# A four-layer gated cross-attention and mixture network on one core: first attention in one pass, spikes counted by thresholds, second experts' work dealt out anew

## The chip, the cores and the metric

The kernel runs on one NeuronCore of a Trainium2 chip. The time is that of the device in microseconds (us); the kernel before has a median of 1668.02 us over 3 runs (1667.48 to 1670.16).

## The reference, cut to what matters

x has 32 x 128 rows of 128 (32 tiles of 128 x 128), ctx 32 x 77 rows of 128. Eight blocks follow each other, each of the form x = x + tanh(gate) * block(layernorm(x)): attention 0, spiking feed-forward, attention 1, mixture 1, attention 2, mixture 2, attention 3, mixture 3. Those that the change touches:

```python
# attention 0, per tile; q = layernorm(x), c = ctx
attn = leaky_relu(c @ q.T, 0.1)                       # 77 x 128
attn = attn / (sqrt(sum(attn**2, over queries) + 1e-8) + 1e-8)
a = softmax(attn.T * 9)                               # over the 77 context rows
cat = concat([q, a @ c])
h, g = tanh(cat @ W_lin + b_lin), sigmoid(cat @ W_gate + b_gate)
out = q * g + h * (1 - g)
# spiking feed-forward
y = relu(q @ W_fc.T)**2 @ W_proj.T
mem = 0
for _ in range(5):
    mem = 0.9 * mem + y - (mem > 1); spikes += (mem > 1)
out = spikes / 5
# mixture 2: 8 experts, the 2 best of each token; even experts gelu, odd silu
h = x @ W1[e] + b1[e]; y = act(h) @ W2[e] + b2[e]
```

## The kernel before, in words

P is 128, S is 77, D is 128, NT is 32 tiles, E is 8 experts. `build` (line 2467) runs the blocks one after the other, each a set of instruction streams, one an engine, with a barrier of all engines behind it. Ahead of most blocks `rstd_block` (line 182) turns the statistics of x into a scale and shift a row, with 8 idle matmuls on TensorE.

**Attention 0** (`l0_attention`, line 255) has three such parts. `l0_scores` makes for every tile the normalized x twice on VectorE (line 225, into a buffer of two and into a store of all tiles), turns it on TensorE (L313), copies it twice on ScalarE (L328, L329), multiplies it with the turned context (L318), takes a tenth on ScalarE (L333), the larger of both on VectorE (L303), and the sum of squares on ScalarE (L337, two instructions). `l0_norms` turns the 32 sums into scales, all at once. `l0_mix` then goes over the tiles again: ScalarE squares and sums the context rows for attention 2 (L407), takes the exponential (L411) and copies (L414, L418); TensorE makes numerator, denominator and the two halves of the 256 wide gate product (L441, L442, L446, L435); VectorE adds the bias (L465), scales and adds (L474), takes a reciprocal (L482) and makes the blend in three steps (L461, L468, L478), the sum into x (L243), and the statistics of the new x (L250, L251). ScalarE's tanh is two instructions of 128 columns (L422, L423). Loops run four tiles a round, with a software pipeline: an engine's work on tile n of one stage stands beside tile n+1 of the stage before. Buffers are mostly two deep, guarded by counting semaphores.

**Feed-forward 0** (`l0_feed_forward`) goes over 16 pairs of tiles: normalized x on VectorE (L225), turned on TensorE (L617), copied on ScalarE (L641), four 256 wide products a pair (L610), relu on ScalarE (L637), square on GpSimd (L655), the second product (L626), then on ScalarE five multiples of y (L646), on VectorE eight steps of spikes and memories and one compare (L541, L545, L555), and on TensorE the sum of the five spike planes by products with an identity (L603), added into x (L575), and two statistics (L590).

**Mixture 2.** Tokens are sorted to 71 tiles of 128 rows of one expert each; `route_top2` (line 1545) is a chain of VectorE operations that picks experts, `build_index` makes the row lists, `run_experts` (line 2107; mixture 1 uses it too, with another branch) does the work. For a tile n: GpSimd gathers the rows (L2147); SyncE loads the expert's up weights with its biases beside them (L2174; a row is 512 + 4 + 128 floats); TensorE turns the rows (L2200) and multiplies (L2208, four chunks, each two instructions and two weight loads); VectorE adds the bias (L2259, from PSUM into hid); ScalarE halves the bias columns (L2230), copies the turned rows (L2235), and makes gelu and tanh of hid (L2244, L2246, 512 columns each); VectorE makes rise (L2268, two inputs in SBUF); hT, the sum of first and rise, is made in two parts, 384 columns on GpSimd (L2161) and 128 on VectorE (L2276); TensorE multiplies with the down weights (L2220, again four chunks of two); VectorE adds the down bias as it reads the result out of PSUM (L2288); SyncE stores it (L2178). GpSimd's stream is in this order: wait for rise of tile n, add, gather tile n+8. TensorE's stream in step t is turn t, up product t-1, down product t-4.

## Time and profile before

| | |
|---|---|
| median of 3 runs | 1668.02 us |
| the profiled execution | 1673.9 us |
| its span in the profile | 1672.1 us, mean TensorE clock 0.848 |
| TensorE matmuls busy | 1299.5 us, 78% |
| VectorE / ScalarE / GpSimd busy | 977.1 / 701.3 / 644.1 us |
| DMA | 102.98 MB, mean 62 GB/s |

The span is the time from the first to the last instruction; the execution has 1.8 us around it. The shares of busy time are averages over eight blocks with different limits, so the blocks have to be read one by one. Durations of one instruction overlap with the next one's on the same engine: the distance of two starts, where nothing is waited for, is shorter than the duration by 0.1 us or so. "Clock" is the share of full speed that was granted to TensorE.

### The profile page before, as it was taken

How to read it: one execution, taken by the hardware profiler on the slowest of the kernel's cores; microseconds unless marked ns; L12 is line 12 of the kernel's file. 1: busy time of each engine (PE TensorE's matmuls, PEld its weight loads, DVE VectorE, ACT ScalarE, POOL GpSimd, SP SyncE). 2: the span in 40 equal slices, each digit the busy share in tenths (PEclk: the TensorE clock that was granted, in tenths of full speed). 3: DMA queues.
4: the chain of work that ended last, by engine and by line, in shares of the span. 5: the costliest groups of instructions: out<-in, count | busy, mean ns of one | idle time of the engine just before them, and what ended most of it. 6: DMA issues, size and time to landing. Idle time of an engine off the chain costs nothing. (4 is left out here: it accounts for less than half of the span.)

```text
span 1672.1 us, 44433 instructions
## 1 busy us (share of the span) xinstructions
PE 1299.5 (78%) x15072; PEld 1022.5 (61%) x15072; DVE 977.1 (58%) x2958; ACT 701.3 (42%) x2047; POOL 644.1 (39%) x849
## 2 busy tenths in 40 slices
PE   4686868999982899598883688856999999953564
PEld 2465756777761798387762588843666667743332
DVE  6696993545457243476658699964344444567421
ACT  4663534555524333244434566632333333334321
POOL 0001321111103553565502799947444442100486
PEclk9978977999975899698976799975788888975798
DMA  3103000000010787111101566621000000050132
GB/s 94 24 17 106 22 2 10 9 8 6 4 52 5 213 248 200 47 47 41 37 21 32 150 192 189 193 68 40 18 19 19 17 16 9 3 176 4 29 43 34
DMA packets 106156, 102.98 MB, mean 62 GB/s; under 512 B 35696, under 2 KB 81584, under 8 KB 105232
## 3 DMA queue, kind: packets, MB, share of 16 engines
q1 hardware_dynamic: 91728, 78.91, 16.2%
q0 software_dynamic: 14272, 22.04, 6.4%
q8 instruction: 92, 1.51, 0.4%
q14 instruction: 64, 0.52, 0.1%
HBM read 79.71 MB, written 19.92 MB: 60 GB/s over the span
## 5 line engine op out<-in xcount | busy, mean ns | idle before, releaser
L962 DVE TENSOR_REDUCE a_nmax<-a_pS 128x8 f32<-128x616 f32 x128 | 102.2, 798 | 164.6 <-PE a_pS L806 157.6
L929 ACT ACTIVATE a_exT<-a_pST 77x2048 f32<-77x2048 f32 x64 | 119.9, 1873 | 81.5 <-PE a_pST L835 81.5
L983 DVE RECIPROCAL a_over<-a_pO 128x128 f32<-128x128 f32 x64 | 61.3, 958 | 124.9 <-issue 45.3
L791 POOL TENSOR_TENSOR a_kS<-a_kT,a_quad 128x308 f32<-128x308 f32 x64 | 44.8, 700 | 194.1 <-ACT a_xT L915 182.3
L830 PE MATMUL a_pST<-a_qT,a_kS 32*77 32x128 f32 x2048 | 118.7, 303 | 0.0
L835 PE MATMUL a_pST<-a_nT,a_pick_s 32*77 32x128 f32 x2048 | 113.5, 294 | 0.0
L806 PE MATMUL a_pS<-a_kS,a_qT 32*128 32x308 f32 x512 | 107.7, 499 | 5.7 <-POOL a_kS L791 3.9
L2268 DVE SCALAR_TENSOR_TENSOR m2e_rise<-m2e_second,m_parity,m2e_hid 128x512 f32<-128x512 f32 x71 | 100.6, 1417 | 0.0
L2220 PE MATMUL m2e_pY<-g_down,m2e_hT 128*128 x568 | 83.1, 290 | 18.8 <-issue 16.3
L2147 POOL DMA_INDIRECT m2e_xg<-rows,m_index x71 | 85.7, 1207 | 14.9 <-issue 14.7
L849 PE MATMUL a_pO<-a_exT,a_own 77*32 77x128 f32 x2048 | 82.6, 278 | 9.9 <-issue 9.3
L2220 PEld LDWEIGHTS m2e_pY<-g_down,m2e_hT 128*128 128x128 f32 x568 | 70.1, 194 | 31.2 <-issue 31.1
L2208 PE MATMUL m1e_pU<-m1e_xT,m1e_w_up 128*128 128x128 f32 x568 | 80.0, 285 | 9.1 <-issue 3.2
L2147 POOL DMA_INDIRECT m1e_xg<-rows,m_index x71 | 67.2, 947 | 48.8 <-PE m1e_pX L2200 31.7
L830 PEld LDWEIGHTS a_pST<-a_qT,a_kS 32*77 32x77 f32 x2048 | 77.1, 161 | 12.7 <-issue 12.0
L655 POOL TENSOR_TENSOR f_sq<-f_act 128x1024 f32<-128x1024 f32 x16 | 32.5, 2034 | 133.7 <-ACT f_act L637 93.8
L2208 PEld LDWEIGHTS m1e_pU<-m1e_xT,m1e_w_up 128*128 128x128 f32 x568 | 71.8, 198 | 14.7 <-issue 14.6
L835 PEld LDWEIGHTS a_pST<-a_nT,a_pick_s 32*77 32x77 f32 x2048 | 79.8, 161 | 0.0
L2208 PE MATMUL m2e_pU<-m2e_xT,m2e_w_up 128*128 128x128 f32 x568 | 77.3, 280 | 2.3 <-issue 2.0
L2161 POOL TENSOR_TENSOR m2e_hT<-m2e_first,m2e_rise 128x384 f32<-128x384 f32 x71 | 71.8, 1011 | 13.1 <-DVE m2e_rise L2268 12.0
L2244 ACT ACTIVATE m2e_first<-m2e_hid,m_parity 128x512 f32<-128x512 f32 x71 | 51.3, 722 | 55.5 <-DVE m2e_hid L2259 54.7
L849 PE MATMUL a_pO<-a_exT,a_vS 77*32 77x128 f32 x2048 | 71.2, 278 | 2.6 <-DVE a_oT L989 2.1
(521 smaller groups left out, 3619.3 us busy)
## 6 DMA issues: line engine op xcount, KB each, us to landing
m2e_w_up<-in_up SPq DMA_DIRECT2D x71, 322.0 KB
m1e_w_up<-in_up SPq DMA_DIRECT2D x71, 256.0 KB
results<-m1e_y SPq DMA_DIRECT2D x71, 64.0 KB
results<-m2e_y SPq DMA_DIRECT2D x71, 64.0 KB
a_ctxT<-in_ctxT SPq DMA_DIRECT2D x64, 38.5 KB, 1.8
g_x<-in_x SPq DMA_DIRECT2D x2, 1024.0 KB, 6.5
g_down_swiglu<-in_down SPq DMA_DIRECT2D x2, 1024.0 KB, 8.1
g_down<-in_down SPq DMA_DIRECT2D x1, 2048.0 KB, 9.1
```

The lines of the kernel that those rows point to most:

```text
L806: pe.matmul(pS[:, i, 0:J * S], group(qT, r)[:, c.v, :], group(kS, r)[:, c.v, :, :].rearrange("p j s -> p (j s)"), start=True, stop=True).t ...
L830: pe.matmul(pST[0:S, q, j * T:(j + 1) * T], group(kS, q)[:, d.v, j, :], group(qT, q)[:, d.v, :], start=True, stop=False)
L835: mm = pe.matmul(pST[0:S, q, j * T:(j + 1) * T], group(pick_s, q)[:, j, :], group(nT, q)[:, d.two, :], start=False, stop=True)
L849: mm = pe.matmul(group(pO, q)[:, part], of[:, q * QUAD + j * 32:q * QUAD + (j + 1) * 32], exT[:, e.two, h * T:(h + 1) * T], start=(j == 0) ...
L929: act.activation(exT[:, d.two, :].rearrange("s (q x) -> s q x", q=G), pST[0:S, :, :], ACT.Exp, scale=float(W) ** -0.5).then_inc(exped, 1)
L962: return dve.tensor_reduce(to, pS[:, :, 0:J * S].rearrange("p q (j s) -> p q j s", s=S), AX.X, ALU.max, negate=True).then_inc(maxed, 1)
L983: dve.reciprocal(over[:, :], pO[:, TOTAL]).then_inc(divided, 1)
L2147: pool.indirect_dma_start(xg[:, n % AHEAD, :], None, rows, bass.IndirectOffsetOnAxis(ap=index[:, n:n + 1], axis=0)).then_inc(xg_in[n % AHE ...
L2161: pool.tensor_tensor(hT[:, n % DEEP, 0:SHARE], first[:, n % DEEP, 0:SHARE], rise[:, n % DEEP, 0:SHARE], ALU.add).then_inc(shared, 1)
L2208: mm = pe.matmul(pU[n % 2][:, c * P:(c + 1) * P], w_up[:, n % KEPT, c * P:(c + 1) * P], xT[:, n % 2, :], start=True, stop=True)
L2220: mm = pe.matmul(pY[n % DEEP][:, 0:D], hT[:, n % DEEP, c * P:(c + 1) * P], mix.w_down[:, bass.ds(e * FH + c * D, D)], start=(c == 0), stop ...
L2268: dve.scalar_tensor_tensor(rise[:, n % DEEP, :], second[:, n % DEEP, :], parity[:, 1, n:n + 1], hid[:, n % DEEP, :], ALU.add, ALU.mult).th ...
```

## The change

It has four parts.

1. **Attention 0 in one pass.** The context rows are loaded once, into a tensor that stays (`g.ctx_rows`), by four DMAs in the first block, ahead of the weights of attention 0; the second reading of the context in `l0_mix` is gone. One loop over t = 0..39, written out, has all stages. A tile's stages stand at distances TURN 1, SCORE 2, WEIGH 5, JOIN 6, MIX 7, ADD 8. TensorE does in step t: turn t-1, score t-2, both gate products t-6, denominator and numerator t-5. ScalarE: tanh t-7 (one instruction of 256 columns; the half is in the weights now), copy t-1, exponential t-5, tenth t-2, square sum t-3, normalized x of tile t (new there, from VectorE), copy of the numerator t-5. GpSimd and VectorE as shown below. The norms are made on GpSimd for two tiles at a time, by two additions and two powers. PSUM banks of the turn and the score are single now.

2. **Spikes by thresholds.** The count of spikes depends on y alone and rises with it, so five constants (`spike_bars`, worked out on the host) replace the recurrence; VectorE compares five times, from PSUM. Normalized x moves to ScalarE. The five multiples on ScalarE and the identity products on TensorE go. TensorE's order in step t is: up product t-2, turn t-1, second product t-3.

3. **The context's sums of squares** (32 x two ScalarE instructions) move from the mix pass to `route_top2` of mixture 1, behind the exponential.

4. **Experts of mixture 2.** The down bias is a product of a row of ones with the expert's bias row; ScalarE copies the result out of PSUM; hT is one VectorE operation; GpSimd only gathers; the halving is gone, and a third parity row (one more small VectorE operation in each routing) holds the half. The weight row is 512 + 4 floats, and up weights are loaded six tiles ahead instead of three.

GpSimd and VectorE in attention 0:

```diff
+            for t in range(SCORE, NT + MIX):
+                k = t - MIX
+                if 0 <= k < NT:
+                    pool.wait_ge(tanhed, k + 1)
+                    if k >= 2:
+                        pool.wait_ge(blended, k - 1)
+                    pool.tensor_tensor(apart[:, k % 2, :], xn[:, k % XS, :], h[:, k % 2, 0:D], ALU.subtract
+                                       ).then_inc(parted, 1)
+                    if k >= 2:
+                        pool.wait_ge(mixed, k - 1)
+                    pool.tensor_tensor(both[:, k % 2, :], xn[:, k % XS, :], h[:, k % 2, 0:D], ALU.add
+                                       ).then_inc(united, 1)
+                n = t - SCORE - 1
+                if 0 <= n < NT and n % 2:
+                    pair = n // 2
+                    v, r = norm[:, n - 1:n + 1], nine[:, n - 1:n + 1]
+                    pool.wait_ge(squared, n + 1)
+                    pool.tensor_tensor(v, v, consts[:, 0:1].broadcast_to([S, 2]), ALU.add).then_inc(rooted, 1)
+                    pool.wait_ge(rooted, pair * ROOT + 1)
+                    pool.tensor_tensor(v, v, consts[:, 1:2].broadcast_to([S, 2]), ALU.pow).then_inc(rooted, 1)
+                    pool.wait_ge(rooted, pair * ROOT + 2)
+                    pool.tensor_tensor(v, v, consts[:, 2:3].broadcast_to([S, 2]), ALU.add).then_inc(rooted, 1)
+                    pool.wait_ge(rooted, pair * ROOT + 3)
+                    pool.tensor_tensor(r, v, consts[:, 3:4].broadcast_to([S, 2]), ALU.pow).then_inc(rooted, 1)
+                if 0 <= k < NT:
+                    pool.wait_ge(blended, k + 1)
+                    pool.wait_ge(united, k + 1)
+                    if k >= 2:
+                        pool.wait_ge(added, k - 1)
+                    pool.tensor_tensor(mix[:, k % 2, :], blend[:, k % 2, :], both[:, k % 2, :], ALU.add
+                                       ).then_inc(mixed, 1)
...
+            for t in range(SCORE, NT + ADD):
+                l, n, k, j, s = t - SCORE, t - WEIGH, t - MIX, t - JOIN, t - ADD
+                if s >= 0:
+                    dve.wait_ge(mixed, s + 1)
+                    dve.scalar_tensor_tensor(g.x[:, s, :], mix[:, s % 2, :], half_gate[:, 0:1], g.x[:, s, :], ALU.mult,
+                                             ALU.add).then_inc(added, 1)
+                if l < NT:
+                    dve.wait_ge(taken, l + 1)
+                    if l >= AS:
+                        dve.wait_ge(exped, l - AS + 1)
+                    dve.tensor_tensor(attn[:, l % AS, :], pS[0:S, 0:T], tenth[:, l % 2, :], ALU.max
+                                      ).then_inc(leaked, 1)
+                if 0 <= j < NT:
+                    dve.wait_ge(begun, j + 1)
+                    if j >= 2:
+                        dve.wait_ge(summed, j - 1)
+                    dve.tensor_tensor(za[:, j % 2, :], pA[j % 2][:, 0:N2], g.b_l0[:, :], ALU.add).then_inc(based, 1)
+                if 0 <= k < NT:
+                    dve.wait_ge(parted, k + 1)
+                    if k >= 2:
+                        dve.wait_ge(mixed, k - 1)
+                    dve.tensor_tensor(blend[:, k % 2, :], h[:, k % 2, D:N2], apart[:, k % 2, :], ALU.mult
+                                      ).then_inc(blended, 1)
+                if 0 <= j < NT:
+                    dve.wait_ge(joined, j + 1)
+                    dve.wait_ge(inverted, j + 1)
+                    dve.wait_ge(based, j + 1)
+                    if j >= 2:
+                        dve.wait_ge(tanhed, j - 1)
+                    dve.scalar_tensor_tensor(z[:, j % 2, :], pB[j % 2][:, 0:N2], rden[:, j:j + 1], za[:, j % 2, :],
+                                             ALU.mult, ALU.add).then_inc(summed, 1)
+                if 0 <= n < NT:
+                    dve.wait_ge(num_copied, n + 1)
+                    dve.reciprocal(rden[:, n:n + 1], pN[n % 2][:, DEN]).then_inc(inverted, 1)
+                if s >= 0:
+                    dve.wait_ge(added, s + 1)
+                    dve.bn_stats(g.bn6[:, s, :], g.x[:, s, :])
+SPIKES, DECAY = 5, 0.9
```

The thresholds in the feed-forward:

```diff
+            def above(n, k):
+                y, to = pY[n % 3][:, 0:T2], count[:, n % 2, k, :]
+                if k == 0:
+                    return dve.tensor_scalar(to, y, BARS[k], None, ALU.is_gt)
+                return dve.scalar_tensor_tensor(to, y, BARS[k], count[:, n % 2, k - 1, :], ALU.is_gt, ALU.add)
+            for t in range(UNITS + 2):
+                a, b, s = t, t - 1, t - 2
+                for i in range(FIRST):
+                    if a < UNITS:
+                        if i == 0:
+                            dve.wait_ge(projected, a + 1)
+                        else:
+                            dve.wait_ge(early, a * FIRST + i)
+                        above(a, i).then_inc(early, 1)
+                    if 0 <= b < UNITS:
+                        if i == 0:
+                            dve.wait_ge(early, b * FIRST + FIRST)
+                        else:
+                            dve.wait_ge(late, b * LATE + i)
+                        if i < LATE:
+                            above(b, FIRST + i).then_inc(late, 1)
+                        else:
+                            dve.scalar_tensor_tensor(both(g.x, b), count[:, b % 2, SPIKES - 1, :], fifth[:, 0:1],
+                                                     both(g.x, b), ALU.mult, ALU.add).then_inc(added, 1)
+                if s >= 0:
+                    dve.wait_ge(added, s + 1)
+                    for i in range(2):
+                        dve.bn_stats(g.bn6[:, 2 * s + i, :], g.x[:, 2 * s + i, :])
```

The experts:

```diff
-        w_free, u_free = (y_made, biased) if gelu else (upped, gated)
+        w_free, u_free = (biased, biased) if gelu else (upped, gated)
...
-                    gather(n)
-                return
-            for n in range(AHEAD):
+            for n in range(N):
                 gather(n)
-            for n in range(N):
-                pool.wait_ge(risen, n + 1)
-                if n >= DEEP:
-                    pool.wait_ge(downed, n - DEEP + 1)
-                pool.tensor_tensor(hT[:, n % DEEP, 0:SHARE], first[:, n % DEEP, 0:SHARE],
-                                   rise[:, n % DEEP, 0:SHARE], ALU.add).then_inc(shared, 1)
-                if n + AHEAD < N:
-                    gather(n + AHEAD)
 
...
-            early = KEPT - DOWN - 1 if gelu else KEPT - UP
+            early = KEPT - UP - 1 if gelu else KEPT - UP
...
                     pe.wait_ge(gated, n + 1)
-                    if gelu:
-                        pe.wait_ge(shared, n + 1)
                     if n >= DEEP:
                         pe.wait_ge(y_made, n - DEEP + 1)
+                    if gelu:
+                        pe.matmul(pY[n % DEEP][:, 0:D], g.ones[0:1, :], mix.b_down[0:1, bass.ds(e * D, D)],
+                                  start=True, stop=False)
                     for c in range(HC):
                         mm = pe.matmul(pY[n % DEEP][:, 0:D], hT[:, n % DEEP, c * P:(c + 1) * P],
-                                       mix.w_down[:, bass.ds(e * FH + c * D, D)], start=(c == 0), stop=(c == HC - 1))
+                                       mix.w_down[:, bass.ds(e * FH + c * D, D)], start=(c == 0 and not gelu),
...
                         act.wait_ge(upped, n + 1)
                         act.activation(first[:, n % DEEP, :], pU[n % 2][:, 0:FH], ACT.Silu).then_inc(acted, 1)
+                n = t - DOWN - 1
+                if gelu and n >= 0:
+                    act.wait_ge(downed, n + 1)
+                    if n >= OUTS:
+                        act.wait_ge(y_out[n % OUTS], n // OUTS * 16)
```

```diff
@@ VectorE
             def gate(n):
...
-                    dve.tensor_tensor(hT[:, n % DEEP, SHARE:], first[:, n % DEEP, SHARE:], rise[:, n % DEEP, SHARE:],
-                                      ALU.add).then_inc(gated, 1)
+                    dve.scalar_tensor_tensor(hT[:, n % DEEP, :], rise[:, n % DEEP, :], 0.5, first[:, n % DEEP, :],
+                                             ALU.mult, ALU.add).then_inc(gated, 1)
...
+            if gelu:
+                for n in range(N + 1):
+                    if n < N:
+                        bias(n)
+                    if n >= 1:
+                        lift(n - 1)
+                        gate(n - 1)
```

## Rows read from the trace of the kernel before

**Rows 1.** The windows view over four stretches: engine busy us (instructions), clock, DMA share.

```profile
20.60:58.70 38.10, 27.81 (x96) 16.96 (x96) 26.33 (x96) 29.28 (x160) 0.00 (x0) 1.00 0.18 33
60.80:144.50 83.70, 61.79 (x257) 48.48 (x258) 70.83 (x290) 49.40 (x226) 0.10 (x1) 0.82 0.06 16
148.40:245.10 96.70, 76.72 (x496) 66.25 (x496) 79.40 (x209) 43.19 (x112) 32.54 (x16) 0.92 0.17 55
932.00:1111.00 179.00, 157.04 (x1206) 143.01 (x1206) 172.63 (x284) 114.24 (x282) 152.40 (x137) 0.98 0.63 177
```

**Rows 2.** Timeline of the mix pass, one unit: start us, us, engine, line.

```profile
113.17 0.42 DVE L465 TENSOR_TENSOR a0b_za<-a0b_pA,g_b_l 128x256 f32<-128x256 f32 x1
...
113.51 0.28 DVE L468 SCALAR_TENSOR_TENSOR a0b_mix<-a0b_h,a0b_mix 128x128 f32<-128x128 f32 x1
113.71 0.48 DVE L474 SCALAR_TENSOR_TENSOR a0b_z<-a0b_pB,a0b_rden,a0b_za 128x256 f32<-128x256 f32 x1
...
114.61 0.46 PE L441 MATMUL a0b_pN<-a0b_ex,a0b_ctxr 77*128 77x128 f32 x2 [0.72 <-DVE a0b_rden L482]
...
115.21 0.39 ACT L411 ACTIVATE a0b_ex<-a_attn,a_nine 77x128 f32 x1
...
115.50 0.28 ACT L414 COPY a0b_xT<-a_xT_all 128x128 f32 x1
115.56 0.59 PE L435 MATMUL a0b_pB<-g_w_l,a0b_numT 128*128 128x256 f32 x2
```

**Rows 3.** Timeline of the score pass, ScalarE: the sum of squares.

```profile
57.07 0.30 ACT L337 ACTIVATE a0s_junk<-a_attn 77x128 f32 x1
...
57.27 0.19 ACT L337 ACTIVATION_READ_ACCUMULATOR a0s_junk<-a_attn  x1
```

**Rows 4.** Timeline of the third cross attention, GpSimd: a chain with a power.

```profile
689.00 0.20 POOL L1117 TENSOR_TENSOR a_moments<-a_moments,a_consts 128x1 f32<-128x1 f32 x1
689.28 0.58 POOL L1119 TENSOR_TENSOR a_scale<-a_moments,a_consts 128x1 f32<-128x1 f32 x1
689.94 0.19 POOL L1121 TENSOR_TENSOR a_scale<-a_moments,a_scale 128x1 f32<-128x1 f32 x1
```

**Rows 5.** Groups of instructions by line, GpSimd: busy us, mean ns.

```profile
L786 POOL TENSOR_TENSOR a_qrow<-a_rotated 128x128 f32<-128x128 f32 x32 | 14.5, 454 | 126.0 <-DVE a_rotated L1002 125.9
```

**Rows 6.** Timeline of the feed-forward, one pair.

```profile
196.45 1.89 PE L610 MATMUL f_pH<-f_xT,g_w_fc 128*128 128x256 f32 x8
...
198.39 0.41 DVE L541 SCALAR_TENSOR_TENSOR f_spike<-f_spike,f_level 128x256 bf16<-128x256 bf16 x1
198.40 1.95 PE L626 MATMUL f_pY<-g_w_proj,f_sq 128*128 128x128 f32 x16
...
199.56 1.51 ACT L646 ACTIVATE f_level<-f_pY 128x256 f32<-128x256 f32 x5
...
200.50 2.12 POOL L655 TENSOR_TENSOR f_sq<-f_act 128x1024 f32<-128x1024 f32 x1 [2.90 <-PE f_pY L626]
```

**Rows 7.** Timeline of the first mixture's routing, ScalarE, with its idle time.

```profile
520.72 0.40 ACT L1725 ACTIVATE m1i_off<-g_up,m1i_col 128x128 f16<-128x128 f16 x1 [17.83 <-DVE m1i_tile L1704]
```

**Rows 8.** The second experts' tile rise: ns min/median/max, first and last start.

```profile
L2268 DVE SCALAR_TENSOR_TENSOR m2e_rise<-m2e_second,m_parity,m2e_hid x71: 733/1501/1585, 937.5 to 1106.3; 128x512 f32<-128x512 f32 x71
...
L2161 POOL TENSOR_TENSOR m2e_hT<-m2e_first,m2e_rise x71: 994/1009/1098, 938.3 to 1107.1; 128x384 f32<-128x384 f32 x71
```

**Rows 9.** Timeline near the end of the second experts, VectorE.

```profile
1096.37 0.68 DVE L2259 SCALAR_TENSOR_TENSOR m2e_hid<-m2e_pU,m2e_w_up 128x512 f32<-128x512 f32 x1
...
1096.97 0.73 DVE L2268 SCALAR_TENSOR_TENSOR m2e_rise<-m2e_second,m_parity,m2e_hid 128x512 f32<-128x512 f32 x1
```

**Rows 10.** Timeline of TensorE's weight loads early in the second experts.

```profile
942.27 0.97 PEld L2220 LDWEIGHTS m2e_pY<-g_down,m2e_hT 128*128 128x128 f32 x8
...
943.27 0.30 PEld L2208 LDWEIGHTS m2e_pU<-m2e_xT,m2e_w_up 128*128 128x128 f32 x2
```

**Rows 11.** Line 972, a two-input VectorE operation beside gathers on GpSimd.

```profile
L972 DVE SCALAR_TENSOR_TENSOR g_x<-a_yg,g_weight,g_x x64: 252/344/376, 1129.6 to 1406.2; 128x128 f32<-128x128 f32 x40, 128x128 f32 x24
```

More of the change, by code:

```diff
@@ L487, in _ @@
-            pipeline(dve, NT, 4, 4, step)
-SPIKES = 5
-DECAY = 0.9
-FREE = [sum(DECAY ** i for i in range(j + 1)) for j in range(SPIKES)]
-def l0_feed_forward(nc, g, io):
-    FC = 512 // P
-    T2 = 2 * T
-    PAIRS = NT // 2
-    XT, HID, SQ, PROJ, LEVEL, EARLY, LATE, ADD = 1, 2, 3, 4, 5, 6, 7, 8
-    def both(tensor, n):
-        return tensor[:, bass.ds(n * 2, 2), :].rearrange("p a d -> p (a d)")
+            dve.tensor_scalar(g.w_l0[:, :, D:N2], g.w_l0[:, :, D:N2], 0.5, None, ALU.mult).then_inc(halved, 1)
@@ new lines, with spike_bars, fired @@
+SPIKES, DECAY = 5, 0.9
+def spike_bars():
+    def fired(y):
+        level, count = np.float32(0), 0
+        for _ in range(SPIKES):
+            level = np.float32(DECAY) * level + y - np.float32(level > 1)
+            count += int(level > 1)
+        return count
+    bars = []
+    for k in range(1, SPIKES + 1):
+        low, high = 0, int(np.float32(4).view(np.int32))
+        while high - low > 1:
+            middle = (low + high) // 2
+            low, high = (low, middle) if fired(np.int32(middle).view(np.float32)) >= k else (middle, high)
+        bars.append(float(np.int32(low).view(np.float32)))
+    return bars
@@ L531, in _ @@
+        @block.gpsimd
+        def _(pool):
+            for n in range(UNITS):
+                pool.wait_ge(relued, n + 1)
+                if n >= 2:
+                    pool.wait_ge(projected, n - 1)
+                pool.tensor_tensor(sq[:, n % 2, :], act1[:, n % 2, :], act1[:, n % 2, :], ALU.mult
+                                   ).then_inc(squared, 1)
         @block.vector
@@ L1653, in _ @@
             act.activation(v, v, ACT.Exp).then_inc(exped, 1)
+            if mix.kind == "softmax_first":
+                for n in range(NT):
+                    if n >= 2:
+                        act.wait_ge(squared, n - 1)
+                    act.activation(junk[:, n % 2, :], g.ctx_rows[:, n, :], ACT.Square,
+                                   accum_out=g.ctx_sum2[:, n:n + 1]).then_inc(squared, 1)
         @block.tensor
@@ L2225, in _ @@
         def _(act):
[L2226 removed]
+            for t in range(N + DOWN + 1):
                 n = t
[L2228 to L2230 removed]
                 if n < N:
```

589 lines of the change are left out of this document (222 added, 367 removed).

## The prediction, made before the changed kernel was run

> **What bounds the kernel now.** I read the kernel by blocks, since its shares are averages. The windows view [rows 1] gives the four stretches that the change touches: score pass 38.1 us, mix pass 83.7 (with the norms between them 123.9, from 20.6 to 144.5), feed-forward 96.7, second experts 179.0. In the mix pass VectorE is the busiest (70.8 of 83.7), and the timeline shows its stream without gaps, while TensorE waits for its reciprocal [rows 2]. In the feed-forward it is VectorE too (79.4 of 96.7, the rest is ramp). In the experts VectorE is busy 172.6 of 179.0, but that hides the cause: rise (L2268) takes 1.50 us at the median and 0.73 at best, and the long ones are those that run beside GpSimd's two-input addition L2161 of 1.01 us [rows 8]. One of the short ones stands at 1096.97 [rows 9]. The 0.77 between is most of GpSimd's 1.01: VectorE stands still while GpSimd adds. A tile takes (1106.3 - 937.5) / 70 = 2.41 us [rows 8].
>
> **Part 1, attention in one pass.** Gone are the second pass over ScalarE's copies, the context squares, the second normalized x and a barrier. The new period must come from the longest loop of waits, not from a sum of one engine. I take distances between starts where nothing is waited for; a hop between engines is 0.04 us (an estimate: GpSimd's chain in rows 4 shows 0.08 between end and start). VectorE alone: sum into x 0.25 (the 0.344 of such an operation [rows 11] less the 0.1 by which successors overlap), maximum 0.20, bias 0.34, blend 0.20, z 0.39, reciprocal 0.1, statistics 0.2 [rows 2]: 1.7 us a tile. TensorE: 115.56 + 0.59 - 114.61 = 1.54 for the four products of today [rows 2] and some 0.3 for turn and score, about 1.8. ScalarE is busy (29.3 + 49.4) / 32 = 2.46 a tile today [rows 1] and loses more than it gets. None of these is the bound. The loop over GpSimd is. Every second step it holds the chain for the norms, and behind that chain, in order, the addition `mix`, on which VectorE's first operation of the next step waits. From z done:
>
> - ScalarE: tanh of 256 columns 0.27 (five operations of 256 in 1.51, the last 0.42 [rows 6]), copy 0.18, exponential 0.29, tenth 0.18 [rows 2], square 0.20 and its read 0.19 [rows 3], with two hops 1.39 us
> - GpSimd: add, power, add, power. Add to power 0.28, power to next 0.66 [rows 4], so 1.88. To 3.27
> - GpSimd: `mix`, as the 0.454 of L786 [rows 5], and a hop. To 3.77
> - `apart` of the next tile starts at once on GpSimd, 0.46. VectorE's sum into x has both inputs in SBUF and waits for it, as rise does for L2161 [rows 8]. To 4.23
> - VectorE: sum 0.25, maximum 0.20, bias 0.34, blend 0.20, z to its end 0.48 [rows 2]. To 5.70
>
> That is two tiles, 2.85 each. The unknown is the power: the rows have one column, the change two. Bounds: two columns cost as one (5.70), or the power's surplus over an addition, 0.38, comes twice in both powers (6.46, 3.23 a tile). I take the first, since an addition of 128 columns costs only 0.26 more than one of one [rows 4, 5]. Below, if no lock hits, 5.24 or 2.62 a tile, or 2.45 if the chain comes early.
> The Trainium skill (SBUF — State Buffer, "Who interferes with whom") says that a VectorE instruction with two SBUF inputs and a GpSimd one that reads SBUF exclude each other for a whole instruction. By that rule a tile takes 2.85, without it 2.62, which is 7 us less over the block.
> Ramp to the first z: five steps of 38.1 / 32 = 1.19 [rows 1], the norms 1.88, then exponential 0.39, numerator 0.46, copy 0.28, product 0.59, z 0.48 [rows 2]: 10.0. Tail 3.0 (tanh, three GpSimd or VectorE steps, sum, statistics, barrier). 10 + 31 x 2.85 + 3 = 101.4. TensorE's clock was 0.82 in the mix pass against 1.00 in the score pass [rows 1]; at the lower of its two levels (1.2 of 2.4 GHz) its tile takes 3.5, above 2.85. If 36% of the time is at that level, 31 x 0.36 x 0.65 = 7 at most; I take 2, as the deep buffers even out. So 103.4 in place of 123.9: **-20.5**.
> Loading the context first puts 1.26 MB and four issues on SyncE's queue ahead of the weights. They have until 20.6 us. Bounds: 0, and 3, if the first turned context waits behind them for a quarter of that megabyte and the issues; I take the middle, **+1.5**.
>
> **Part 2, thresholds.** VectorE's pair becomes five compares and a sum, each as the 0.41 of a 256 wide two-input operation [rows 6], and two statistics of about 0.28 (as an operation of 128 columns in rows 2), at most 3.0 us. TensorE loses the identity products: up product and turn 198.40 - 196.45 = 1.95 [rows 6], second product 16 loads, twice the 0.89 of eight (943.27 - 942.27 less the 0.11 of the turn between [rows 10]), 1.78. Together 3.73, so **TensorE becomes the bound**. GpSimd's square is 2.12 [rows 6], and must end before the second product a step later; relu (1.1, four times the 0.27 of 256 columns) ends 3.0 after the step's start, the square at 5.1, the product comes at 3.73 + 1.95 = 5.7. ScalarE gives up 24 us of multiples and gets 32 normalizations, which I put at 0.5 each (over the 0.39 of the exponential, as they take two operands a row); at 43.2 busy in 96.7 [rows 1] it is far from the bound. Ramp to the first second product 7.0 (normalize, turn, copy, up product 1.89, relu 1.1, square 2.12), then 15 x 3.73 + 1.78 = 57.7, then five dependent compares, sum and statistics 3.3: 68.0 for 96.7, **-28.7**. Bounds: 25 and 31.
>
> **Part 3.** 32 squares with their reads, 0.3 each between starts or a little more [rows 3]: 10 to 13 us of ScalarE, in 17.83 us where it sits idle behind the exponential while VectorE routes [rows 7]. **0**. If the routing were shorter, the rest over 13 us would show. One more parity operation in either routing: **+0.3**.
>
> **Part 4, experts.** GpSimd only gathers, so rise falls to 0.73 and nothing locks VectorE: an operation with two SBUF inputs beside gathers stays at 0.344, at most 0.376 [rows 11]. VectorE: bias 0.60 to the next start, rise 0.78 (hT waits for its end), hT as an operation of the same form and size 0.64: 2.02. TensorE without waits, from the weight loads: down product and turn 1.00, up product 0.89 [rows 10], 1.89. New on it is the bias product, which the trace doesn't show: bounds nothing, and a quarter of a down product, 0.22. I take the upper, as its moving side is as wide as a chunk's (128 columns in two instructions). The skill (TensorE: Matmul & The Clock Gate, "Why this matters for your kernels") says that a single product of short contraction takes as long as a full one; without it VectorE's 2.02 would be the bound, 7 us less. So 2.11 on TensorE against 2.02 on VectorE, 2.12 with the little waits of two engines so close: 71 x (2.41 - 2.12) = **-20.6**. ScalarE has 0.63 + 0.63 + two copies, 1.7. What hides its copy of the result is that gap. By the shapes DMA falls from 450 to 392 KB a tile, and a weight buffer is freed by the bias operation, earlier than now, so loads are not late.
>
> **Sum**: -20.5 + 1.5 - 28.7 + 0.3 - 20.6 = -68. The profiled execution took 1673.9 (span 1672.1), 5.9 above the median of 1668.0; against it 1606, against the median **1600 us**.
>
> **Rivals.**
> 1. *GpSimd's powers or TensorE's low level set attention 0.* Powers of 3.23 a tile give 31 x 0.38 = 12 us more, the low level throughout 31 x 0.65 = 20 more. For it: the mix pass ran at 0.82. Against: the work is denser now. About 1615. Chance 0.22.
> 2. *Attention 0 is freer than I think*, at 2.45 a tile, and the experts at VectorE's 2.02: 12 and 7 us less. About 1580. Chance 0.14.
> 3. *Experts stay at 2.4*, because TensorE's queue, with its address arithmetic and a gap ahead of the down product, was a bound itself. Against: it ran 1.00 + 0.89 at 942 without a gap [rows 10]. About 1620. Chance 0.13.
> 4. *The feed-forward stalls at the square*: 0.6 us of slack is little, and a lock of the sum into x by the square (2.12) would bring up to 1 us a pair, 16 us. About 1616. Chance 0.07.
> 5. *Slower than before.* GpSimd's powers on [77, 2] are an order dearer. Parts 2 and 4 give 49.3, so attention 0 must take 171 us or more, which is 156 / 31 = 5.05 a tile or 10.1 a pair, 4.4 over my loop: each of the two powers would have to cost 2.8 us in place of 0.58. At 3.5 a pair takes 5.8 more and the result is 1690. Against it stands the row [rows 4]. Chance 0.01.
>
> The Trainium skill (GPSIMD Engine Reference, "Engine selection") advises against moving elementwise additions to GpSimd, at about twice VectorE's time. Twice 0.28 is 0.56 where the row has 0.454; with it the loop gets 0.2 longer a pair and the result is 1603, inside the forecast.
>
> **Numbers.** The forecast (1588 to 1610) has 0.43. The range goes from 1577 (attention at 2.45, experts at 2.02, nothing lost at the start) to 1626 (rival 3 with a little of rival 1). A difference under 0.2%, 3.3 us, can't be told from none. Faster by more: 0.98. Within: 0.01. Slower: 0.01.
>
> **What would show it.** Attention from 20.6 to about 124; on GpSimd four small operations every second tile, and VectorE's sum waiting for `mix`. In the feed-forward TensorE without idle time, 3.7 us a pair. In the experts rise at 0.73 in all 71, hT near 0.73, a tile 2.12, VectorE with small gaps. I am wrong if rise stays at 1.5, if attention's tile is over 3.3, or if later blocks, which are untouched (their clock may shift), move by over 5 us.

## The result, and the profile after

The changed kernel took 1643.14 us in the median (1633.00 to 1647.70), the kernel before 1670.23 (1665.32 to 1685.12) on the same chip: a ratio of 0.9815, with an interval of 0.978 to 0.985. That is faster beyond the noise, by about 2%, but by 27 us and not by the 68 forecast, and outside the range. The profiled execution has a span of 1641.5 us against 1672.1, 30.6 less. Most of the missing 37 us is in one place.

Where the 30.6 came from, by the first instruction of each block in the two profiles (a minus is time gained in the block):

| block | before, us | after, us | in this block | forecast |
|---|---|---|---|---|
| attention 0 ends | 144.19 | 124.83 | -19.4 | -19.0 |
| feed-forward ends | 245.27 | 200.25 | -25.7 | -28.7 |
| attention 1 ends | 480.48 | 435.51 | +0.1 | 0 |
| mixture 1, attention 2 end | 866.09 | 821.51 | +0.4 | +0.3 |
| mixture 2 ends | 1115.03 | 1077.15 | **+6.7** | **-20.6** |
| attention 3 ends | 1465.60 | 1421.65 | -6.1 | 0 |
| end of span (mixture 3) | 1672.1 | 1641.5 | +13.4 | 0 |

The windows view of the three changed stretches answers to [rows 1]: attention 0, feed-forward, second experts.

```profile
20.80:124.80 104.00, 74.42 (x352) 53.51 (x352) 63.39 (x227) 66.16 (x257) 71.53 (x165) 0.95 0.07 13
128.70:200.20 71.50, 62.66 (x416) 57.10 (x416) 41.11 (x129) 33.12 (x64) 30.29 (x16) 0.95 0.23 74
889.30:1074.90 185.60, 180.85 (x1337) 162.72 (x1336) 144.74 (x213) 117.10 (x282) 70.74 (x64) 0.97 0.52 141
```

Attention 0 is 104.0 us long and the feed-forward 71.5, near the 103.4 and 68.0 of the prediction. The experts are longer than before, 185.6 against 179.0, although VectorE is now busy only 144.7. What is new is TensorE, at 180.9 of 185.6. The tile `rise` of the changed experts answers to [rows 8]:

```profile
L2248 DVE SCALAR_TENSOR_TENSOR m2e_rise<-m2e_second,m_parity,m2e_hid x71: 741/743/752, 894.8 to 1070.2; 128x512 f32<-128x512 f32 x71
L2256 DVE SCALAR_TENSOR_TENSOR m2e_hT<-m2e_rise,m2e_first x71: 691/693/693, 895.5 to 1071.0; 128x512 f32<-128x512 f32 x71
```

All 71 are short now, and hT takes 0.693. VectorE gained what was forecast. Yet a tile takes (1070.2 - 894.8) / 70 = 2.506 us, against 2.41 before. The weight loads of one tile on TensorE say why (PEld in the timeline; the start of one group to the start of the next is what TensorE spends on it):

```profile
1002.89 0.29 PEld L2196 LDWEIGHTS m2e_pY<-g_bias_down,g_ones 1*128 1x128 f32 x2
1003.31 0.97 PEld L2199 LDWEIGHTS m2e_pY<-g_down,m2e_hT 128*128 128x128 f32 x8
1004.19 0.14 PEld L2178 LDWEIGHTS m2e_pX<-g_ident,m2e_xg 128*128 128x128 f32 x1
1004.30 0.97 PEld L2186 LDWEIGHTS m2e_pU<-m2e_xT,m2e_w_up 128*128 128x128 f32 x8
1005.40 0.29 PEld L2196 LDWEIGHTS m2e_pY<-g_bias_down,g_ones 1*128 1x128 f32 x2
```

From the bias product's loads (L2196) to the down product's 0.42 us; down product 0.88, turn 0.11, up product 1.10 until the next bias product. The eight loads of an up product take 0.97, and in [rows 10] the group after such loads starts 0.89 behind their start. Here it starts 1.10 behind, so there is a hole of 0.20 ahead of the bias product, and the bias product itself takes 0.42, near twice the 0.22 of the forecast. The sum is 2.51, the tile. VectorE waits for it, and ScalarE for VectorE (idle time in brackets):

```profile
1003.00 0.69 DVE L2239 SCALAR_TENSOR_TENSOR m2e_hid<-m2e_pU,m2e_w_up 128x512 f32<-128x512 f32 x1 [0.36 <-PE m2e_pU L2186]
...
1003.79 0.72 ACT L2219 ACTIVATE m2e_first<-m2e_hid,m_parity 128x512 f32<-128x512 f32 x1 [0.85 <-DVE m2e_hid L2239]
```

### The profile page after: what moved, and what is told of

The parts are those of the page before. It is cut to its first block and busy times, and to the rows that moved or that the text cites. A ratio compares the mean times of both kernels' runs of the same rounds, so it can differ in the third digit from the quotient of the medians.

```text
span 1641.5 us, 43259 instructions
## 1 busy us (share of the span) xinstructions
PE 1306.4 (80%) x15134; PEld 1032.6 (63%) x15134; DVE 875.8 (53%) x2646; ACT 693.4 (42%) x1934; POOL 633.0 (39%) x942
## 5 line engine op out<-in xcount | busy, mean ns | idle before, releaser
L2137 POOL DMA_INDIRECT m2e_xg<-rows,m_index x71 | 77.5, 1092 | 90.3 <-PE m2e_pX L2178 82.2
L2186 PEld LDWEIGHTS m2e_pU<-m2e_xT,m2e_w_up 128*128 128x128 f32 x568 | 72.5, 200 | 4.4 <-issue 4.4
L831 PEld LDWEIGHTS a_pO<-a_exT,a_own 77*32 77x32 f32 x2048 | 61.2, 111 | 21.0 <-issue 20.7
L2260 DVE TENSOR_TENSOR m1e_hT<-m1e_first,m1e_pU 128x256 f32<-128x256 f32 x71 | 29.7, 419 | 80.4 <-ACT m1e_first L2225 30.9
```

What stands on the lines that cost most here:

```text
L831: mm = pe.matmul(group(pO, q)[:, part], of[:, q * QUAD + j * 32:q * QUAD + (j + 1) * 32], exT[:, e.two, h * T:(h + 1) * T], start=(j == 0) ...
L2137: pool.indirect_dma_start(xg[:, n % AHEAD, :], None, rows, bass.IndirectOffsetOnAxis(ap=index[:, n:n + 1], axis=0)).then_inc(xg_in[n % AHE ...
L2186: mm = pe.matmul(pU[n % 2][:, c * P:(c + 1) * P], w_up[:, n % KEPT, c * P:(c + 1) * P], xT[:, n % 2, :], start=True, stop=True)
```

## The experiments

Each kernel's ratio to the kernel before comes from runs on the same chip. The runs came in three groups (e1 to e4, e5 to e8, e9 to e12), and medians of one group are compared with each other, not across groups. What a single stretch does is read in its profile.

**Three theories of the experts' 2.51.** A, change of shape: TensorE loads a weight of one row only when the full products before have ended, and full weights only when the one-row product has ended. B, its queue: register arithmetic and address instructions. C, a loop over two tiles through ScalarE's copy of the result, which stands behind its two activations.

### e1: the bias product over all 128 rows

```diff
-bias_down2 = m.sb("bias_down2", [1, E * D])
+bias_down2 = m.sb("bias_down2", [P, E * D])   # zeroed by GpSimd at the start, row 0 loaded
-pe.matmul(pY[n % DEEP][:, 0:D], g.ones[0:1, :], mix.b_down[0:1, bass.ds(e * D, D)],
+pe.matmul(pY[n % DEEP][:, 0:D], g.ones[:, :], mix.b_down[:, bass.ds(e * D, D)],
```

> The bias product contracts over all 128 rows (ones by a bias tile whose rows 1 to 127 are zero) in place of one row; the result is the same. Base: the changed kernel, 2.50 us a tile. Theory A (change of shape: the one-row weights are loaded only when the products before have ended, 0.20 us lost, and the next full weights only when the one-row product has ended, 0.20 more): a full-row product costs 0.22 like a quarter of a down product, TensorE needs 1.00 + 0.89 + 0.22 = 2.11, a tile takes 2.10 to 2.15, the time falls by 70 x 0.37 = 26 us. Theory B (TensorE's queue: register arithmetic and address instructions cost the 0.4): nothing of the queue changes, so 2.50 a tile, no difference. Theory C (ScalarE's copy of the result behind its two activations closes a loop over two tiles): at most 0.1 us a tile, 7 us.

Measured: 2.133 us a tile, 1595.71 us in the median, ratio 0.9558 (0.9525 to 0.9591). Its loads over one tile:

```profile
980.39 0.14 PEld L2182 LDWEIGHTS m2e_pX<-g_ident,m2e_xg 128*128 128x128 f32 x1
980.50 0.97 PEld L2190 LDWEIGHTS m2e_pU<-m2e_xT,m2e_w_up 128*128 128x128 f32 x8
981.40 0.30 PEld L2200 LDWEIGHTS m2e_pY<-g_bias_down,g_ones 128*128 128x128 f32 x2
981.62 0.97 PEld L2203 LDWEIGHTS m2e_pY<-g_down,m2e_hT 128*128 128x128 f32 x8
982.51 0.14 PEld L2182 LDWEIGHTS m2e_pX<-g_ident,m2e_xg 128*128 128x128 f32 x1
```

The up product now takes 0.90 and the bias product 0.22; both holes are gone, by zeros alone. B falls, of C nothing is left to explain, and of A it is shown that the change of the number of rows costs the time. That a load waits for the end of the products before it is how A explains this; no run shows the wait itself. Nor is it shown which operand matters, as e1 widens both, nor what other numbers of rows would cost.

### e2: no bias product

The product is left out, so the output lacks the down bias of the second mixture.

> The bias product is left out (so the down bias of the second mixture is missing from the output); ScalarE still copies the result. Theory A: TensorE falls to 1.89 and VectorE becomes the bound at 2.02 to 2.10 a tile, 28 to 34 us less than the changed kernel's 2.50. Theory B: the arithmetic stays ahead of the down product, one address and the 0.22 go: 2.25 to 2.30 a tile, 14 to 18 us less. Theory C: the loop loses 0.42 in two tiles: 2.3 a tile.

Measured: 2.080 a tile, ratio 0.9497 (0.9449 to 0.9545). That is VectorE: its three operations start 0.60, 0.85 and 0.60 apart (2.05), where the forecast had 2.02. From 2.506 to 2.080 is what the product cost, less what VectorE takes back; a full-row product costs 0.05 beyond this.

### e3: the one-row product twice in a row

```diff
+pe.matmul(pY[n % DEEP][:, 0:D], g.ones[0:1, :], mix.b_down[0:1, bass.ds(e * D, D)], start=False, stop=False)
```

The bias is added twice.

> The one-row bias product is issued twice in a row (so the bias is added twice in the output). Theory A: the second has the shape of the first, so it costs 0.22 to 0.25, 2.73 a tile, 16 us more than the changed kernel. Theory B: one more address instruction and product, as the first 0.42, 2.92 a tile, 29 us more. Theory C: 0.1 to 0.2 a tile, about 10 us more.

Measured: 2.763 a tile, 2.73 in the stretch shown (the granted clock was 0.96 over all tiles, against 0.98 in the changed kernel).

```profile
980.63 0.97 PEld L2186 LDWEIGHTS m2e_pU<-m2e_xT,m2e_w_up 128*128 128x128 f32 x8
981.72 0.29 PEld L2196 LDWEIGHTS m2e_pY<-g_bias_down,g_ones 1*128 1x128 f32 x2
981.94 0.30 PEld L2198 LDWEIGHTS m2e_pY<-g_bias_down,g_ones 1*128 1x128 f32 x2
982.36 0.74 PEld L2201 LDWEIGHTS m2e_pY<-g_down,m2e_hT 128*128 128x128 f32 x6
```

The second product starts 0.22 behind the first, the price of a full-row one. The 0.42 comes again between the last one-row product and the full weights. So a product of one row is not dear; going from 128 rows to one and back is, by 0.20 each way.

### e4: fixed addresses

```diff
-e = experts.of(n)
+e = 0 if gelu else experts.of(n)      # and plain slices in place of bass.ds(...)
```

The down product and its bias use expert 0 for every tile, so the output of the second mixture is another one.

> In the second mixture TensorE takes expert 0's down weights and down bias for every tile at fixed addresses: no register arithmetic and no address instructions in its queue; same products and shapes (the output uses the wrong expert's weights in the down product). Theory A: 2.48 to 2.50 a tile, no difference. Theory B: the 0.2 ahead of the bias product and the 0.2 behind it go, 2.1 a tile, 28 us less; half of it if only the arithmetic counts. Theory C: no difference.

Measured: 2.504 a tile. The loads have the same 1.10 and 0.42. This is rival 3 of the prediction, at nearly its time for this block but not with its reason: without the queue's arithmetic a tile takes 2.504 in place of 2.506.

### e6: the old experts under the other three parts

> Parts 1 to 3 of the change with the experts of the second mixture as they were before (GpSimd adds three quarters of hT, VectorE adds the down bias, no bias product). If the change of shape on TensorE is what made part 4 a loss, a tile takes 2.41 as before, against 2.50 in the changed kernel, and the kernel is 6 to 7 us faster than the changed one, with 45 us gained up to the second mixture. If part 4 as made had been a gain, this kernel would be slower than the changed one.

Measured: 2.411 a tile, and `rise` long again.

```profile
L2257 DVE SCALAR_TENSOR_TENSOR m2e_rise<-m2e_second,m_parity,m2e_hid x71: 735/1501/1580, 889.6 to 1058.4; 128x512 f32<-128x512 f32 x71
```

Ratio 0.9696 (0.9627 to 0.9766), beside 0.9812 (0.9718 to 0.9907) for the changed kernel with a longer warm-up (e8) in the same group. The intervals overlap. The stretch itself is clear, 168.8 us from first to last `rise` against 175.4 in e8 and in the changed kernel. Part 4 as made is a loss, though it freed VectorE.

### e7: VectorE adds the bias, as before

```diff
-pe.matmul(pY[...], g.ones[0:1, :], mix.b_down[...], start=True, stop=False)
-act.copy(y[:, n % OUTS, :], pY[n % DEEP][:, 0:D])
+dve.tensor_tensor(y[:, n % OUTS, :], pY[n % DEEP][:, 0:D], w_up[:, n % KEPT, B_DOWN], ALU.add)
```

> The changed kernel, but VectorE adds the down bias while it takes the result out of PSUM, as before the change; no bias product, no copy of the result on ScalarE; VectorE makes the whole of hT and GpSimd only gathers. VectorE then has 0.61 + 0.78 + 0.64 + 0.28 = 2.31 a tile, TensorE 1.89: 2.31 to 2.36 a tile, 10 to 13 us less than the changed kernel's 2.50, and rise at 0.74 in all 71. Should rise go back to 1.5, GpSimd's addition is not what held VectorE in the kernel before, and a tile takes 3 us.

Measured: 2.150 a tile, better than the 2.31 expected, ratio 0.9596 (0.9508 to 0.9684). VectorE's stream of one tile:

```profile
979.25 0.74 DVE L2239 SCALAR_TENSOR_TENSOR m2e_rise<-m2e_second,m_parity,m2e_hid 128x512 f32<-128x512 f32 x1
979.90 0.29 DVE L2259 TENSOR_TENSOR m2e_y<-m2e_pY,m2e_w_up 128x128 f32<-128x128 f32 x1
980.11 0.68 DVE L2247 SCALAR_TENSOR_TENSOR m2e_hT<-m2e_rise,m2e_first 128x512 f32<-128x512 f32 x1
980.71 0.68 DVE L2230 SCALAR_TENSOR_TENSOR m2e_hid<-m2e_pU,m2e_w_up 128x512 f32<-128x512 f32 x1
981.31 0.74 DVE L2239 SCALAR_TENSOR_TENSOR m2e_rise<-m2e_second,m_parity,m2e_hid 128x512 f32<-128x512 f32 x1
```

From `rise` to hT it is 0.86 with the addition between them, and 0.85 without it (e1: 980.19 to 981.04). hT has to wait for the end of `rise`, and the addition of 0.28 fills that wait. By the means it costs about 2.150 - 2.080 = 0.07 a tile, the second being e2's time without it; in single stretches a tile takes 2.06 with it (979.25 to 981.31) and 2.05 without, and e7's mean has 3.8 us of waits for weight loads in it. The operation that part 4 took off VectorE was nearly free there. Of the 0.28 that e1 gains over the 2.411 of the old experts, e7 has 0.26. What e7 shares with e1, and e6 lacks, is that GpSimd adds nothing and that ScalarE halves no bias. The short `rise` points to the first; the halving was not tried alone.

### e9: attention 0 without powers, feed-forward with more compares

On top of e1, products stand in place of the two powers (the first attention's scale is then a constant), and VectorE makes two spare compares a pair in the feed-forward.

```diff
-pool.tensor_tensor(v, v, consts[:, 1:2].broadcast_to([S, 2]), ALU.pow)
+pool.tensor_tensor(v, v, consts[:, 1:2].broadcast_to([S, 2]), ALU.mult)
```

> The full-row kernel with products in place of GpSimd's two powers in attention 0 (so the scale of its exponential is a constant and the first attention is wrong), and in the feed-forward two more compares of 256 columns a pair of tiles on VectorE, whose results nobody uses. If the norm chain stands in the loop of attention 0 with its whole length, a pair takes 5.70 less the powers' surplus over an addition (0.49 and 0.42 in the changed kernel's timeline): 4.8, and the block gets 14 us shorter. If something else bounds the pair, the block gains under 3 us. Feed-forward: if TensorE bounds it (3.71 a pair, VectorE without waits 2.65), 0.70 more on VectorE changes nothing, 3.70 to 3.75 a pair; if VectorE or a loop through it is the bound, 4.4 a pair, 11 us more.

Measured: a pair of tiles takes 4.80 (from 64.28 to 69.08 between two scales on GpSimd), against 5.70 in e1, and the feed-forward's first activation comes 12.8 us earlier (120.4 against 133.2). The chain stands in the loop. What is left is a second loop, of 2.40 a tile, which the prediction did not have:

```profile
66.28 0.48 DVE L472 SCALAR_TENSOR_TENSOR a_z<-a_pB,a_rden,a_za 128x256 f32<-128x256 f32 x1
...
67.86 0.29 DVE L453 TENSOR_TENSOR a_attn<-a_pS,a_tenth 77x128 f32<-77x128 f32 x1 [0.58 <-ACT a_tenth L372]
...
68.68 0.48 DVE L472 SCALAR_TENSOR_TENSOR a_z<-a_pB,a_rden,a_za 128x256 f32<-128x256 f32 x1
```

From z it goes over ScalarE's tanh, copy, exponential and tenth to VectorE's maximum, and on to the next z. It holds in both steps of a pair here, with four short operations of the chain in one of them. In e1 the step without a chain takes the same 2.40 and the step with it 3.30 (z at 61.85, 65.15 and 67.55).

The feed-forward's pair took (177.8 - 120.4) / 15 = 3.83 against 3.71 in e1. But the changed kernel's second profile (e12), without the spare compares, takes (190.1 - 132.6) / 15 = 3.83 too. The windows of e9 and e12 have the same clock, 0.96, where e1 has 0.99:

```profile
120.40:177.80 57.40, 56.45 (x376) 51.75 (x375) 41.55 (x129) 30.07 (x58) 28.41 (x15) 0.96 0.25 85
```

```profile
132.60:190.10 57.50, 56.55 (x377) 51.80 (x377) 33.11 (x103) 30.16 (x59) 28.41 (x15) 0.96 0.25 85
```

So of the 0.70 more on VectorE nothing shows. VectorE does not bound this loop, and TensorE, busy 56.5 of 57.4, does.

### e5: VectorE takes what waits for GpSimd last

On top of e1, blend and the sum into x stand behind z and the reciprocal in VectorE's step.

> The full-row bias product, and in attention 0 VectorE takes blend and the sum into x, which wait for GpSimd, behind z and the reciprocal in each step, not ahead of them. Base: the full-row run (attention 0 with 5.70 us a pair of tiles, the experts 2.13 us a tile). If the loop of the prediction bounds attention 0 (norm chain of 2.05 us on GpSimd, then mix, then VectorE's first operation, on to z, tanh, apart), z no longer waits for it, and the bound is the busiest engine, GpSimd with 6 x 0.45 + 2.05 = 4.8 or ScalarE with about 5.0 a pair: 4.8 to 5.2 us a pair, 8 to 14 us less over 31 tiles. If TensorE's low clock or the powers alone bound it, a pair stays at 5.6 to 5.8. The experts stay at 2.13.

Measured: 5.72 a pair (90.00 to 95.72 between two first powers). The expectation missed. VectorE no longer waits for `mix`, but GpSimd's `mix` now waits 1.04 us for blend, and ScalarE's exponential 0.82 for the scale; VectorE's maximum waits 1.12 for the tenth behind that exponential (at 64.10). The chain stays in a loop by another way round. The ratio is 0.9525 (0.9439 to 0.9611).

### e10: one chain for four tiles

On top of e1, the chain takes 77 x 4 every fourth step, with rings of 12 and 8 and the exponential two steps later.

> The full-row kernel, with the norm chain of attention 0 taken for four tiles every fourth step in place of two every second (77 x 4, deeper rings, two more steps from scores to exponential). If the chain stands in the loop with its length, four tiles take 11.4 less 2.05 plus some 0.2 for wider powers, 9.5; the block gets 8 x 1.9 = 15 us shorter, less about 4 us for the longer start: 11 us. If something else is the bound: 4 us slower for the start. The experts stay at 2.13.

Measured: 11.15 us for four tiles (78.44 to 89.59 between two scales) in place of 11.40, and the feed-forward begins 4 us later than in e1 (137.3 against 133.2). Missed: 0.25 gained where 1.9 was expected. e9 says why. The second loop holds every tile at 2.40, so the chain of 2.05 had added only 5.70 - 4.80 = 0.90 a pair; the rest lay beside that loop. The chain for four has powers of 1.08 and 1.01, takes 2.70 in all (76.72 to 79.42), and adds 11.15 - 4 x 2.40 = 1.55. Its length may not be counted whole. The ratio is 0.9712 (0.9589 to 0.9835).

### e8, e11, e12: the mixture that nobody touched

Mixture 3 lost 13 us. Its router's eight sums of logits, in the changed kernel's profile and in a second profile of the same kernel (e12), first and last start:

```profile
L1470 DVE TENSOR_TENSOR m_logits<-m3f_pG,g_bias_router x8: 191/192/193, 1438.4 to 1458.2; 128x32 f32<-128x32 f32 x8
```

```profile
L1470 DVE TENSOR_TENSOR m_logits<-m3f_pG,g_bias_router x8: 191/192/193, 1459.9 to 1470.2; 128x32 f32<-128x32 f32 x8
```

19.8 us against 10.3, by the same code. The windows view has the clock: first the stretch from the end of mixture 1 to the first sum of logits in mixture 2, which is attention 2 with a little at both ends, and then this one, of the first profile and of the second.

```profile
622.40:831.50 209.10, 168.67 (x1491) 142.11 (x1490) 127.85 (x503) 81.33 (x300) 94.09 (x166) 0.80 0.14 38
1431.00:1459.00 28.00, 26.16 (x112) 23.00 (x112) 10.04 (x44) 4.80 (x9) 0.00 (x0) 0.50 0.43 127
```

```profile
622.40:849.30 226.90, 188.32 (x1491) 161.33 (x1490) 128.28 (x504) 82.18 (x300) 94.29 (x166) 0.72 0.12 34
1453.50:1471.00 17.50, 15.56 (x112) 13.49 (x112) 10.03 (x44) 4.84 (x9) 0.00 (x0) 0.86 0.49 145
```

At a granted clock of 0.50, TensorE's lower level (1.2 GHz) throughout, the stretch takes ten us more; just ahead the engines had waited 7.4 us for the mixture's weights (6.4 in the kernel before, whose clock rose). The length of this wait does not decide it: e1 waits 7.85 there and has 10.3, e2 waits 6.62 and has 19.8. The second profile has 0.86 there, and in its place loses 17.8 us in attention 2, at 0.72 against 0.80. Of the 14 profiles of this study the long stretch shows in two, the changed kernel's first and e2. So it is no fixed cost of the change. Whether the kernel before has it as often, its one profile can't say.

> The changed kernel with 28 in place of 8 idle products on TensorE at the start of the third mixture, while its weights are loaded. If the third mixture lost 9.5 us in the changed kernel's profile because TensorE stood still for 7 us and then worked at the low clock (granted clock 0.50, one tile's turn 421 ns against 272), the router's stretch now takes 10.3 us between the first and the last sum of logits in every profile, against 19.8. If the changed kernel itself keeps the clock low there, 19.8 stays. The experts of the second mixture repeat the changed kernel's 2.50 us a tile.

Measured: 10.3, ratio 0.9812 (0.9718 to 0.9907). With two long cases in 14 profiles this shows nothing for the warm-up, and the ratio is that of the changed kernel (0.9815).

> The kernel of the run before with the longer warm-up of TensorE in the third mixture (28 idle products in place of 8). It should take 0.5 to 5 us less in the median than that, because the router's stretch of 19.8 us no longer occurs, and about 55 us less than the changed kernel in the same call, if the chain stands in the loop of attention 0.

Measured: 1612.11 us in the median, 8 less than e10 in the same group, within the spread (1600.85 to 1631.07), and 35 less than the changed kernel, not 55.

> The changed kernel itself, on the same chip as the three others. 2.50 us a tile in the experts, 5.70 a pair in attention 0, 3.71 a pair in the feed-forward. If the granted clock after the loads of the third mixture is a matter of chance, the router's stretch takes either 10.3 or 19.8 us; if the changed kernel fixes it, 19.8 again.

Measured: 1647.30 us, ratio 0.9841 (0.9672 to 1.001); 2.546 a tile (the granted clock was 0.82 in the first 43 us of that block, 1.00 later). The router's stretch took 10.3 here, with the same kernel.

**The best version** with a right output is e1: 1595.71 us against 1669.71 of the kernel before. In the same group e4, which takes the changed kernel's time per tile, has 1631.41. e5, which is e1 with two operations moved, can't be told from it: 0.9525 against 0.9558, with intervals that overlap.

## Why the prediction was wrong, by its own steps

**Part 1 came out near, 19.4 for 19.0, and some of that was luck.** The pair of tiles has the predicted length, and VectorE waits for `mix` as forecast. GpSimd over one pair, and VectorE behind `mix`:

```profile
95.27 0.45 POOL L314 TENSOR_TENSOR a_apart<-a_xn,a_h 128x128 f32<-128x128 f32 x1 [0.48 <-ACT a_h L349]
95.69 0.45 POOL L318 TENSOR_TENSOR a_both<-a_xn,a_h 128x128 f32<-128x128 f32 x1
96.18 0.19 POOL L325 TENSOR_TENSOR a_norm<-a_norm,a_consts 77x2 f32<-77x2 f32 x1
96.45 0.77 POOL L327 TENSOR_TENSOR a_norm<-a_norm,a_consts 77x2 f32<-77x2 f32 x1
97.29 0.19 POOL L329 TENSOR_TENSOR a_norm<-a_norm,a_consts 77x2 f32<-77x2 f32 x1
97.56 0.69 POOL L331 TENSOR_TENSOR a_nine<-a_norm,a_consts 77x2 f32<-77x2 f32 x1
98.22 0.45 POOL L337 TENSOR_TENSOR a_mix<-a_blend,a_both 128x128 f32<-128x128 f32 x1
```

```profile
93.00 0.53 DVE L443 SCALAR_TENSOR_TENSOR g_x<-a_mix,a_half_gate,g_x 128x128 f32<-128x128 f32 x1 [1.30 <-POOL a_mix L337]
93.45 0.28 DVE L449 TENSOR_TENSOR a_attn<-a_pS,a_tenth 77x128 f32<-77x128 f32 x1
93.65 0.41 DVE L455 TENSOR_TENSOR a_za<-a_pA,g_b_l 128x256 f32<-128x256 f32 x1
93.98 0.27 DVE L460 TENSOR_TENSOR a_blend<-a_h,a_apart 128x128 f32<-128x128 f32 x1
94.26 0.48 DVE L468 SCALAR_TENSOR_TENSOR a_z<-a_pB,a_rden,a_za 128x256 f32<-128x256 f32 x1
```

From one `apart` to the second next (89.57 to 95.27 in the whole timeline) 5.70 us, the number of the prediction. Its terms were off in opposite ways. From the end of z into the chain it goes over tanh, `apart` and `both`, 1.43, and not over my five operations of ScalarE, 1.39. The chain takes 2.05 for 1.88, as a power of two columns takes 0.69 or 0.77 where I had the one-column 0.58. The way from the maximum to the end of z takes 1.29 for 1.22. Against these stands VectorE's sum, which I had at 0.71, a wait of 0.46 for `apart` and 0.25 of its own: it takes 0.45 (93.00 to 93.45). Beside `apart` it is 0.53 long, and 0.34 where `apart` does not run (94.93), so 0.20 of the 0.46 is there. The Trainium skill (SBUF — State Buffer, "Who interferes with whom") says that two such operations exclude each other; the trace agrees that VectorE's is held up, by this 0.20.

The ends were off too. The first z ends 14.1 us behind the block's start where I had 10.0, the 31 distances between z take 86.9 for 88.4, and the 2 us for the clock do not show. Of the 1.5 us for loading the context 0.2 is seen (the block starts at 20.8 for 20.6). e5, e9 and e10 add that I had one loop where there are two: the second takes 2.40 a tile, so about 1.15 us of the chain lie beside other work. The bound of 3.23 a tile did not occur. Rivals 1, 2 and 5 are out.

**Part 2 was right in its body, short at its ends.** Loads of TensorE from the first pair on:

```profile
130.86 3.06 PEld L574 LDWEIGHTS f_pH<-f_xT,g_w_fc 128*128 128x128 f32 x8 [0.86 <-ACT f_xT L554]
134.01 0.50 PEld L583 LDWEIGHTS f_pT<-g_ident,f_xn 128*128 128x128 f32 x2
135.91 1.59 PEld L574 LDWEIGHTS f_pH<-f_xT,g_w_fc 128*128 128x128 f32 x8 [1.40 <-ACT f_xT L554]
137.52 0.36 PEld L583 LDWEIGHTS f_pT<-g_ident,f_xn 128*128 128x128 f32 x2
137.85 1.87 PEld L593 LDWEIGHTS f_pY<-g_w_proj,f_sq 128*128 128x128 f32 x16
139.63 1.60 PEld L574 LDWEIGHTS f_pH<-f_xT,g_w_fc 128*128 128x128 f32 x8
141.26 0.35 PEld L583 LDWEIGHTS f_pT<-g_ident,f_xn 128*128 128x128 f32 x2
141.58 1.86 PEld L593 LDWEIGHTS f_pY<-g_w_proj,f_sq 128*128 128x128 f32 x16
```

From 137.85 to 141.58 is 3.73, the forecast, and over all sixteen pairs 3.71 (rival 4 is out: the square is ready in time; e12 has 3.83, at the lower clock). The first square product stands 9.1 behind the start where I had 7.0: the first up product ran at the low level (granted clock 0.50 from 130.8 to 134.0), its loads 3.06 in place of 1.60. The tail is 6.9 for 5.1. With 0.5 won in the body that is the missing 3.5 us of this stretch.

**Part 3 was right**: from mixture 1's first sum of logits to its experts' first up product it is 57.2 us (445.7 to 502.9) for 57.0 before (490.4 to 547.4). The 0.4 of the table is a sum of two differences: up to its last result mixture 1 is 2.3 shorter, and from there attention 2 is 2.7 longer, at a granted clock of 0.80 against 0.83.

**Part 4 failed in one term.** I priced the bias product, which the trace of before did not show, from "bounds nothing, and a quarter of a down product, 0.22", and took the upper as safe. The real bound was not the upper: it cost 0.62, as 0.22 of its own and 0.20 for each of the two changes of shape. Nothing in rows 10 has such a change within the experts, since all products there have 128 rows. Everything else in this part held: VectorE's three operations 0.60, 0.85 and 0.67 apart in e1 where I had 0.60, 0.78 and 0.64 (so it is level with TensorE, at 2.12 both), `rise` short in all 71, the copy hidden. The DMA of a tile fell to 386 KB and not 392 (258 of weights, 64 gathered, 64 stored; the forecast's sum was wrong, and nothing rests on it). e1, where only the shape differs, takes 2.133, the forecast being 2.12. The page that I cited (TensorE: Matmul & The Clock Gate, "Why this matters for your kernels", of the Trainium skill) says that a product over few rows takes as long as a full one. That agrees with e3, whose second product takes 0.22. It was no bound on what surrounds the product. The error is 71 x (2.506 - 2.12) = 27 us, of 37. Rival 3 had nearly this time for the block, by the address arithmetic, which e4 rules out; I gave it 0.13.

**The rest** is 3.0 us by the table in the feed-forward, at its ends, and 7.3 in two blocks that nobody touched. I had "later blocks move by over 5 us" as a sign against me, and two did, by -6.1 and +13.4. The granted clock moved with them: 0.83 for 0.81 in attention 3, and in mixture 3 0.50 for 1.00 over the router's sums (9.5 of the 13.4) and 0.87 for 0.91 in its experts. e12 shows that blocks of one and the same kernel move by up to 17.8 between profiles. For the sum of one profile I should have had 10 us of that in the range.

## What to carry to other kernels

Price an added instruction with its neighbours: here one product of another shape cost 0.20 us on each side beyond its own 0.22. Pad a small product to its neighbours' shape before judging it, and take a bound as a bound only if a row shows it in that place. Before an operation is moved off an engine, look whether it fills a wait there; the one moved here had cost about 0.07 us of its 0.28. Before a chain is shortened, look for the next loop behind it; here it stood 0.90 us a pair away. And before a block that nobody touched is explained, take a second profile of the same kernel.

## What the runs showed of the hardware, unexpected

- TensorE between products of 128 rows and of one: 0.20 us lost each way (up product 1.10 in place of 0.90, bias product 0.42 in place of 0.22; one-row products in a row 0.22). In the trace the product's start then falls together with its load (1002.89 for both), where it else follows 0.10 behind.
- GpSimd's power on 77 partitions: 0.69 to 0.77 us for two columns and 1.01 to 1.08 for four, against 0.58 for one on 128, and 0.19 for an addition of two.
- The granted clock of a block of unchanged code moved between 0.72 and 0.83 from one profile to the next (attention 2: 226.9 us and 206.4), and between 0.50 and 0.86 in mixture 3's router (19.8 and 10.3 us).
